# Moments of the next layer norm taken in the expert FFNs, whole norms in the output projections

### What is the reference?

```python
def _layernorm(x, axis=-1, eps=1e-05):
    m = jnp.mean(x, axis=axis, keepdims=True)
    v = jnp.var(x, axis=axis, keepdims=True)
    return (x - m) / jnp.sqrt(v + eps)
...
    x = x + 0.5 * _L1_ffn_ref(_layernorm(x, axis=-1), ...)   # expert FFN      <-
    x = x + _L1_attn_ref(_layernorm(x, axis=-1), ...)        # convolution
    x = x + 0.5 * _L1_ffn_ref(_layernorm(x, axis=-1), ...)   # expert FFN      <-
    x = x + 0.5 * _L2_ffn_ref(_layernorm(x, axis=-1), ...)   # quantised FFN
    x = x + _L2_attn_ref(_layernorm(x, axis=-1), ...)        # ends in ctx @ Wo + bo  <-
    x = x + 0.5 * _L2_ffn_ref(_layernorm(x, axis=-1), ...)   # quantised FFN
    x = x + 0.5 * _L3_ffn_ref(_layernorm(x, axis=-1), ...)   # attention with a temper, then experts
    x = x + _L3_attn_ref(_layernorm(x, axis=-1), ...)        # ends in out @ Wo.T + bo  <-
    x = x + 0.5 * _L3_ffn_ref(_layernorm(x, axis=-1), ...)
    return x
```

### What was edited?

The expert FFN, after its additions to a chunk, takes the moments of that chunk for the next stage's norm; the next stage only scales. The output projection takes moments, roots and scalings of each chunk behind the two additions to it, the scaling one chunk late; the next stage only transposes and copies. The fence ahead of the next stage still waits for the last addition to x. Which parts are already done is told by two new flags of `Norm`.

```diff
--- before.py
+++ after.py
@@ -188,7 +188,7 @@
 
 
     def __init__(self, chip, before):
-        self.c, self.before, self.ends = chip, before, []
+        self.c, self.before, self.ends, self.next = chip, before, [], None
 
     def fence(self, e):
         for end in self.before.ends:
@@ -270,8 +270,10 @@
 class Norm:
 
 
-    def __init__(self, chip, turns=True):
+
+    def __init__(self, chip, turns=True, moments=True, scales=True):
         self.c, self.turns, sig = chip, turns, chip.sig
+        self.takes_moments, self.scales = moments, scales
         self.seen = sig.claim("tile_seen", NT)
         self.moments = sig.claim("tile_moments", NT)
         self.root = sig.claim("deviation_rooted", NC)
@@ -300,9 +302,9 @@
 
     def vector(self, e):
         for k in range(NC + 1):
-            if k < NC:
+            if k < NC and self.takes_moments:
                 self.moments_of(e, k)
-            if k:
+            if k and self.scales:
                 self.scale(e, k - 1)
 
     def rooted(self, e, k):
@@ -317,7 +319,7 @@
 
     def scalar(self, e):
         for k in range(NC + 1):
-            if k < NC:
+            if k < NC and self.scales:
                 self.rooted(e, k)
             if k and self.turns:
                 self.keep(e, k - 1)
@@ -999,14 +1001,14 @@
 
 
 class ExpertFFN(Stage):
-    def __init__(self, chip, before, experts):
+    def __init__(self, chip, before, experts, turns):
         super().__init__(chip, before)
         self.x, sig = experts, chip.sig
         at = EXPERTS
         self.HT = [None, None]
         for k in range(2):
             self.HT[k], at = chip.take(at, 2 * E, CH)
-        self.norm = Norm(chip)
+        self.norm = before.next or Norm(chip)
         self.logits = Logits(chip, chip.ep("gate1"))
         self.kept = sig.claim("logits_kept", 1)
         self.route = Route(chip)
@@ -1018,6 +1020,7 @@
                              2 * E, self.HT, [chip.tail[:, 0:CH], chip.tail[:, CH:2 * CH]])
         self.down = sig.claim("expert_down", 2 * NT)
         self.added = sig.claim("expert_added", E * NT)
+        self.next = Norm(chip, turns=turns, moments=False)
         self.ends = [self.added[-1], self.down[-1], self.hidden.acted[-1]]
 
     def tensor(self, e):
@@ -1097,6 +1100,8 @@
                     e.scalar_tensor_tensor(c.X[:, i, :], c.bank(4 + g % 4)[:, (ex % 4) * P:(ex % 4 + 1) * P],
                                            c.prob[:, i, ex:ex + 1], c.X[:, i, :], ALU.mult,
                                            ALU.add).then_inc(self.added.sem, 1)
+            e.wait_ge(*self.added[E * TPC * k - 1])
+            self.next.moments_of(e, k - 1)
 
     def scalar(self, e):
         self.fence(e)
@@ -1125,7 +1130,7 @@
             tile, at = chip.take(at, TOEP)
             self.toep.append(tile)
         self.ring = [sig.dma(f"toeplitz_in{k}", NK // RING - (k < EARLY_TOEP)) for k in range(RING)]
-        self.norm = Norm(chip, turns=False)
+        self.norm = before.next or Norm(chip, turns=False)
         self.cleared = sig.claim("signal_padded", 1)
         self.flipped = sig.claim("signal_flipped", NC)
         self.spread = sig.claim("signal_spread", NC)
@@ -1251,9 +1256,9 @@
             si[k], at = chip.take(at, CH)
         self.HT = HT
         self.loaded = sig.dma("quantised_weights_in")
-        self.norm = Norm(chip)
+        self.norm = before.next or Norm(chip)
         self.scaled = sig.claim("quantised_weights_scaled", 1)
-        self.next = Norm(chip) if carry else None
+        self.next = Norm(chip, moments=False, scales=False) if carry else None
         self.hidden = Hidden(chip, self.norm.turned, lambda k: wf[:, k * P:(k + 1) * P],
                              lambda k: wf[:, H2 + k * P:H2 + (k + 1) * P], H2 // P, HT, si)
         self.down = sig.claim("quantised_down", NC)
@@ -1542,8 +1547,7 @@
         super().__init__(chip, before)
         sig = chip.sig
         self.weights, self.transform = weights, transform
-        self.carried = before.next if isinstance(before, QuantisedFFN) else None
-        self.norm = self.carried or Norm(chip)
+        self.norm = before.next or Norm(chip)
         self.ones = sig.claim("values_ones", 1)
         self.padded = sig.dma("rows_padded", 4)
         self.projected = sig.claim("qk_product", NC)
@@ -1623,8 +1627,7 @@
     def vector(self, e):
         self.fence(e)
         self.transform.vector_first(e)
-        if not self.carried:
-            self.norm.vector(e)
+        self.norm.vector(e)
         for k in range(NC + 2):
             if k < NC:
                 self.transform.vector(e, k, self)
@@ -1644,7 +1647,7 @@
         c = self.c
         self.fence(e)
         for k in range(NC + 1):
-            if k < NC and not self.carried:
+            if k < NC and self.norm.scales:
                 self.norm.rooted(e, k)
             if k:
                 self.norm.keep(e, k - 1)
@@ -2080,6 +2083,7 @@
         self.turn = Turn(chip, chip.XNT, chip.CTX, (0, 1))
         self.product = TokenProduct(chip, self.turn, weights)
         self.biased = chip.sig.claim("out_biased", NC)
+        self.next = Norm(chip, moments=False, scales=False)
         self.ends = [self.biased[-1], self.product.used[-1], self.product.made[-1], self.turn.even[-1]]
 
     def tensor(self, e):
@@ -2092,6 +2096,8 @@
     def scalar(self, e):
         self.fence(e)
         self.turn.scalar(e)
+        for k in range(NC):
+            self.next.rooted(e, k)
 
     def vector(self, e):
         c = self.c
@@ -2105,6 +2111,11 @@
             e.tensor_tensor(xs, self.product.acc(k), xs, ALU.add).then_inc(self.product.used.sem, 1)
             e.wait_ge(*self.product.used[k])
             e.tensor_tensor(xs, xs, bc(self.bias, TPC), ALU.add).then_inc(self.biased.sem, 1)
+            e.wait_ge(*self.biased[k])
+            self.next.moments_of(e, k)
+            if k:
+                self.next.scale(e, k - 1)
+        self.next.scale(e, NC - 1)
 
 
 class Table:
@@ -2497,9 +2508,9 @@
         then(Lowrank)
         wide = then(Wide)
         then(Lowrank, experts)
-        then(ExpertFFN, experts)
+        then(ExpertFFN, experts, False)
         then(Convolution, wide.early)
-        then(ExpertFFN, experts)
+        then(ExpertFFN, experts, True)
         then(QuantisedFFN, True)
         then(Prepare, chip.ep("wqkv2"), Rope(chip, chip.ep("cos2"), chip.ep("sin2"), chip.ep("bqkv2")))
         late = chip.sig.dma("late_in")
```

### What did one profiled run look like?

One profiled execution on the slowest core, in us unless ns is written; L12 is line 12 of the kernel. 1 busy time (PEld: TensorE's weight loads), 2 busy tenths in 40 slices (PEclk: granted clock), 3 DMA queues, 4 the chain that ended last, 5 costly groups with the idle time before them and its releaser, 6 DMA issues.

```text
span 3921.3 us, 72644 instructions
## 1 busy us (share of the span) xinstructions
PE 3532.2 (90%) x29471; PEld 1448.1 (37%) x29471; DVE 3028.7 (77%) x6609; ACT 2291.2 (58%) x2654; POOL 155.6 (4%) x417
## 2 busy tenths in 40 slices
PE   5989889889999997899999978589997999999896
PEld 3756656622222224222222255222224222222362
DVE  5345535689999974799999745789974999999547
ACT  2222232238888884388888832247784588888721
POOL 0000000010000000100000000200001000000000
PEclk8889989869999998699999989789998799999988
DMA  0010430130000001300000000300003100000000
GB/s 28 2 52 1 96 66 1 28 97 22 2 2 2 2 2 32 97 2 2 2 2 2 2 22 1 109 12 2 2 3 91 30 2 2 2 2 2 23 1 11
DMA packets 33092, 84.53 MB, mean 22 GB/s; under 512 B 10322, under 2 KB 25494, under 8 KB 26358
## 3 DMA queue, kind: packets, MB, share of 16 engines
q1 hardware_dynamic: 32614, 78.22, 7.5%
q10 hardware_dynamic: 144, 1.66, 0.1%
HBM read 65.13 MB, written 14.73 MB: 20 GB/s over the span
## 4 chain that ended last, share of the span: by engine, by line
PE 46%; DVE 44%; ACT 4%; issue 2%; SPq 2%; DMA 1%; POOL 1%; ACTq 0%; DVEq 0%
DVE pm L2051 37%; PE ps L1985 8%; PE ps L1943 6%; PE ps L964 3%; PE ps L967 3%; PE ps L2274 3%; PE ps L1966 3%; PE ps L1043 3%; PE ps L2250 3%; SPq L1360 1%; ACT arena L2009 1%; PE ps L1227 1%; PE ps L763 1%; DVE XN L298 1%; PE ps L1982 1%
## 5 line engine op out<-in xcount | busy, mean ns | idle before, releaser
L2051 DVE TENSOR_REDUCE pm<-ps 128x1 f32<-128x512 f32 x3456 | 2108.8, 681 | 93.9 <-PE ps L1943 88.3
L2009 ACT ACTIVATE arena<-ps 128x1024 f32<-128x1024 f32 (+1 forms) x1856 | 1855.9, 1002 | 436.8 <-PE ps L1966 309.3
L1943 PE MATMUL ps<-arena 64*128 64x512 bf16 (+1 forms) x3712 | 1303.3, 398 | 56.1 <-DMA arena<-parts_dram 43.7
L1985 PE MATMUL ps<-arena,VA 128*16 128x256 f32 (+1 forms) x13824 | 1078.6, 384 | 29.2 <-ACT EV L2030 24.2
L1966 PE MATMUL ps<-arena 64*128 64x512 bf16 (+1 forms) x3520 | 1016.1, 379 | 9.8 <-DMA arena<-m_dram 9.1
L1943 PEld LDWEIGHTS ps<-arena 64*128 64x128 bf16 x3712 | 329.4, 93 | 1110.0 <-DVE pm L2051 857.7
L1985 PEld LDWEIGHTS ps<-arena,VA 128*16 128x16 f32 x13824 | 228.2, 94 | 506.3 <-ACT arena L2009 402.3
L1966 PEld LDWEIGHTS ps<-arena 64*128 64x128 bf16 x3520 | 186.4, 94 | 64.6 <-issue 49.3
L983 ACT ACTIVATE EV<-ps 128x512 f32<-128x512 f32 x128 | 76.2, 597 | 203.3 <-PE ps L964 203.3
L995 DVE TENSOR_TENSOR arena<-EV,ps 128x512 f32<-128x512 f32 x128 | 87.9, 686 | 125.1 <-PE ps L967 120.5
L964 PE MATMUL ps<-XNT,arena 128*128 128x512 f32 x304 | 161.0, 612 | 2.3 <-DVE arena L1279 1.5
(11 more groups left out here) (274 smaller groups left out, 2803.8 us busy)
## 6 DMA issues: line engine op xcount, KB each, us to landing
arena<-parts_dram SPq DMA_DIRECT2D x192, 128.0 KB, 3.0
parts_dram<-parts SPq DMA_DIRECT2D x32, 384.0 KB, 2.9
arena<-k_dram SPq DMA_DIRECT2D x20, 528.0 KB, 11.4
arena<-in_pad SPq DMA_DIRECT2D x16, 512.0 KB, 7.9
parts<-k_dram SPq DMA_DIRECT2D x8, 528.0 KB, 6.3
arena<-in_w SPq DMA_DIRECT2D x4, 1024.0 KB, 5.9
VA<-k_dram SPq DMA_DIRECT2D x4, 528.0 KB, 7.1
arena<-in_w12T SPq DMA_DIRECT2D x1, 2048.0 KB, 13.2
```

The lines of the kernel that those rows point to most:

```text
L1943: ins = e.matmul(bank[:, 0:w], QR[half(par), q, 2 * g + pp, qt * P:(qt + 1) * P], KT[half(par), kc, 2 * g + pp, 0:w], start=True, stop=True)
L1985: ins = e.matmul(c.bank(4)[32 * hh:32 * hh + VW, a:b], c.VA[:, j, GH * g + hh, :], self.PB[:, (first + hh) % self.PBS, a:b], start=j == 0 ...
L2009: e.activation(self.PB[:, s:s + 2, offs[0]:CH], c.bank(t % 4, 2).rearrange("p (a t) -> p a t", a=2)[:, :, offs[0]:CH], ACT.Exp, scale=self ...
L2051: e.tensor_reduce(top, bank, AX, ALU.max).then_inc(self.emptied_v.sem, 1)
```

### How long did it take before?

| what | value |
|---|---|
| time, median of 3 (range) | 3926.1 us (3924.16 to 3926.88) |
| the profiled execution: time, span | 3923.09 us, 3921.3 us |
| TensorE, VectorE, ScalarE busy | 90%, 77%, 58% of the span |
| granted TensorE clock, mean | 0.925 of full speed |
| first expert FFN: x complete, first product of the convolution (L1227) | 437.7 us, 451.56 us |
| second expert FFN: x complete, first hidden product (L964) | 723.88 us, 735.13 us |
| first output projection: x complete, first hidden product (L964) | 1499.5 us, 1515.83 us |
| second output projection: x complete, first temper weights into TensorE (L1501) | 2983.73 us, 2990.98 us |
| quantised weights, issue to landing, two loads | 3.6 and 4.4 us |

### What was predicted before the run?

The attention heads, most of the span, stay untouched; what moves is four gaps where TensorE waits for VectorE's norm. From 3926.1 us, -6.2 - 4.3 + 2.3 = -8.2 us gives 3917.9 us, expected between 3912 and 3923.

### Did it help?

Run time stayed within half a per cent, down by 0.23%.

The changed kernel takes 3914.86 us, the median of 12 runs (3909.48 to 3920.32), against 3923.6 us for the kernel before, in 12 runs beside it (3920.19 to 3928.69). The ratio is 0.9977, with a 95% interval of 0.9968 to 0.9986: 9.0 us less (5.5 to 12.6), 0.23%; the plain difference of the two medians is 8.7 us. The prediction said 3917.9 us, which is 8.2 us less than the 3926.1 us that it started from. The profiled execution was the slowest of the changed kernel's runs (3920.32 us), so its span of 3918.2 us says little: 2.0 us of it were lost ahead of the first changed stage (the first expert FFN's first addition to x starts at 327.9 us, before at 325.9 us). Two executions of the kernels in the experiments took 9739.04 and 8186.9 us, over twice the usual time and for a reason that is not known, and the ratios are worked out without them.

The account below looks back on a forecast made before the run.

Parts of the forecast that it names:

- The call that the gain would exceed 0.2%: Whole kernel: faster by over 0.2% at a chance of 0.52, within 0.2% at 0.44, slower at 0.04.
- The expert FFNs: Gaps ahead of the convolution and behind the second expert FFN: early moments save about 3.1 us each, 6.2 us in all.
- The moments inside the expert FFN: Three of four chunks' moments, 1.15 us each, go under the experts' matmuls, where VectorE has slack.
- the way to a slower kernel that was named: Expert FFN moments delay hidden products, first projection gives only 1 us, second loses 3 us: 3928.8 us; slower had chance 0.04.
- The first projection: Gap behind it: four scalings escape GpSimd's table work, first hidden product near 1511.5 instead of 1515.83, a gain of 4.3 us.
- One danger that the forecast named: First projection, in the slower case: table work meets the weights' scaling, leaving a gain of only 1 us; slower had chance 0.04.
- The second projection: Gap behind it: temper weights come after the whole norm; less ScalarE's saved table loads, a loss of about 2.3 us.

### Why was the prediction right?

The main cause of the 9.0 us is that three gaps in which TensorE waited for a norm became shorter by more than a fourth grew. One gain of 5.8 us comes from the expert FFNs, whose VectorE has room for the moments, and another of 5.8 us from the first output projection, where the norm's scalings no longer meet GpSimd's table work; 2.5 us are lost at the second projection. The traces give -2.3 us on average in the convolution, -3.5 us behind the second expert FFN, -5.8 us behind the first projection and +2.5 us behind the second, each up to a point in the next stage: -9.1 us in sum, against 9.0 us measured (5.5 to 12.6). The forecast for the same parts was -6.2 us, -4.3 us and +2.3 us, so each term had the right sign and no term was more than 1.5 us off; the sum of -8.2 us is not owed to large errors that cancelled. The call that the gain would exceed 0.2% was made at a chance of 0.52, and the measured 0.23% has an interval of 0.14% to 0.32%. Run apart, the two parts of the change gained 6.3 and 4.7 us, 11.0 us in sum; the intervals are too wide to tell that from 9.0 us.

- The expert FFNs were forecast to give 6.2 us, 3.1 us each. With only the moments in the expert FFNs, and the projections as before, the kernel gained 6.3 us (3.1 to 9.8). Behind the second expert FFN, the last addition to x is followed by the first hidden product after 7.64 us instead of 11.25 us, and up to the first product of the down projection the gain is 3.4 to 3.5 us in three traces. Ahead of the convolution the first product came 3.4 us earlier, but the convolution as a whole went from 99.2, 99.5 and 99.2 us in three traces without the early moments to 98.8, 96.0 and 96.1 us in three with them: 2.3 us on average, and 0.4 us in the worst.
- The moments inside the expert FFN cost nothing, as forecast. From the convolution's last addition to the end of the second expert FFN it is 187.2, 187.0 and 186.9 us in three traces with them and 187.0, 186.9 and 187.0 us in three without, and the additions of the first expert FFN span 111.4 us in all six, though three chunks put 3.4 us more on VectorE in each. So the way to a slower kernel that was named, the next hidden products pushed back, did not happen.
- The first projection was forecast to give 4.3 us and gave 5.1 us up to the first hidden product, 5.8 us up to the last down product of the FFN. The reason given was right, and is shown: in the old kernel with GpSimd's table work merely made to wait until VectorE had scaled the quantised weights, which it does behind the norm, the gap from the first addition to the first hidden product fell from 21.72 to 16.69 us, as far as with the change (16.62 us), and the kernel gained 5.9 us (2.4 to 9.4) with no other edit. The term was sized 0.8 us too small up to that product: the weights came when forecast, but the product followed the start of their scaling by 0.8 us, where about 1.5 us had been allowed. The rest lies in TensorE's clock: before, it was granted 0.50 for the first 4 us behind the first hidden product, after the change 0.50 for 2 us and then 0.79, so the first chunk took 0.7 us less. One danger that the forecast named, the table work meeting the scaling of the weights instead, was missed narrowly: in three traces with the norm in the projection GpSimd started 0.08, 0.17 and 0.20 us after that scaling's end.
- In the kernel before, six scalings ran beside GpSimd's table work and took 0.81 to 2.04 us each, against 0.34 us alone. Each of them ended 0.08 us after the GpSimd instruction beside it, while GpSimd's instructions took 0.93 and 1.88 us there as they do alone; the statistics of four tiles beside the same work kept their 274 ns. The Trainium skill, page "SBUF — State Buffer", section "Who interferes with whom", says that VectorE and GpSimd share a pair of ports, that a `tensor_scalar` can take it whole, that whoever issues second waits for the other's whole instruction, and that a VectorE instruction outside such modes with at most one input in SBUF doesn't meet GpSimd. By that rule these scalings can wait and the statistics don't, and the trace agrees on both; which of the two issued first in each pair the recorded starts don't settle (those of the scalings are mostly 0.03 to 0.08 us earlier, though it is they that took longer).
- The second projection was forecast to lose 2.3 us and lost 3.1 us at the first load of the temper weights and 2.5 us by the third chunk after it (28.6 us from the first addition to the fourth such load before, 31.1 us after). The sum of these weights behind the norm was the reason given, less something back from table loads that ScalarE saves. It saves two, and 0.6 us came back between the first and the fourth load; no run separates the two. With the sum moved to the projection's start, where VectorE waits anyway, the first load came after 13.47 us instead of 15.78 us, and the fourth after 29.5 us.

The forecast did not say how little is left of the projections' part once scalings and table work no longer meet: with the meeting taken out of the old kernel, moving the norm into the first projection is worth 0.07 us more up to the first hidden product and about 0.2 us up to the last down product, and at the second projection, where no scaling was slow before, it is a loss.

### What carries over to other kernels?

Work taken along from the next stage is free only where its engine waits: the moments under the experts' matmuls cost nothing, the norms in the projections delayed the fence by 6 us and were paid for. Before a stage is rebuilt to shorten a gap, look for instructions in it that take several times their usual duration, and for what runs beside them: here one wait on GpSimd brought all that the first projection's rebuilding brought. And when work moves ahead of a fence, look for short work that stood at the fence for another engine's sake, and move it too.

### What did the runs show of the hardware that was not expected?

The convolution, with the same instructions, took 98.8 us in one trace and 96.0 and 96.1 us in two others. In the slow one TensorE, back from a wait of 5.4 us for its ring of loads and the shifts behind them, ran at a granted clock of 0.53 for 6.8 us; in one of the fast ones, back from 5.0 us, at 0.77 for 6.6 us, and in the kernel before, back from 5.2 us, at 0.77 for 6.4 us. A stage that stops and starts passed on a lead of 3.4 us nearly whole in two traces and hardly at all in the third, so a single trace did not tell what the lead was worth. What decides how long TensorE stays at 1.2 GHz after such a wait was not settled.
